# Linear-attention denominators kept by channel, statistics on ScalarE, keys turned earlier, and gating read from PSUM

## What was changed

The denominators of the attention are made by one product of a block-diagonal matrix of ones (`own_head`) with the 256 columns of query times key sum, so that they come out by channel and spread over each head's 8 channels; ScalarE adds the epsilon on the way out of PSUM and VectorE inverts 128x256 of them. Before, 128x32 were made by token, inverted, spread, transposed and copied. The key half is transposed ahead of the second scores, and ScalarE's list follows. The statistics of the attention's output come from accumulated sums of an Identity and a Square pass on ScalarE, in place of VectorE's statistics instructions; GpSimd divides the sum of squares by 128. `att_shift` moves one step earlier in VectorE's list. In the convolution the two unfolded halves stay in PSUM, and two multiplies of 256 elements read them there. The diff, cut to its core:

```diff
-CONSTS = 8
+CONSTS = 10
@@ kept_rstd (GpSimd; over_d holds 1/D)
+            squared = mean_var[:, first:first + n, 1]
+            if m == 1:
+                pool.tensor_tensor(squared, squared, over_d[:, 0:n], ALU.mult).then_inc(e_var, n)
+                pool.wait_ge(e_var, first + n)
-            pool.tensor_tensor(here, mean_var[:, first:first + n, 1], eps_tile[:, 0:n], ALU.add).then_inc(e_eps, n)
+            pool.tensor_tensor(here, squared, eps_tile[:, 0:n], ALU.add).then_inc(e_eps, n)
@@ buffers
-        out_c = scores_odd[:, 2 * PT:3 * PT]
-        den_wide, recip = spect_y[:, 0, 0:L], spect_y[:, 0, L:2 * L]
-        den = sb("den", [P, AT * HEADS])
+        den = spect_y[:, :, 0:L]
@@ TensorE
                 if m == 1 and k < 3:
                     pe.wait_ge(a_v, B)
-                    pe.wait_ge(a_recip_copied, B - 2 + k)
+                    pe.wait_ge(a_den_copied, min(B - 1 + k, B))
...
                 mm(pe, bank[1][:, L:2 * L], w_attn_sb[:, D:2 * D], normed_t[:, 0:L]).then_inc(a_proj, 1)
+                wait(pe, a_den_copied, b - 1)
...
                 pe.wait_ge(a_qz, b + 1)
-                wait(pe, a_y, b)
-                for t in range(AT):
-                    last = mm(pe, bank[2][:, 2 * P + t * HEADS:2 * P + (t + 1) * HEADS], qz[:, r, t * P:(t + 1) * P],
-                              head_of)
-                last.then_inc(a_den_mm, 1)
+                pe.wait_ge(a_v, min(b + 2, B))
+                wait(pe, a_den_copied, b)
+                if b == B - 1:
+                    pe.wait_ge(e_route, routed_to("is_top", 1, 0))
+                mm(pe, bank[0][:, L:2 * L], own_head, qz[:, r, :]).then_inc(a_den_mm, 1)
...
                 pe.wait_ge(a_state, b + 1)
+                wait(pe, a_y, b)
...
-            def att_recip(i, r):
-
-                b = 2 * i + r
-                pe.wait_ge(a_wide, b + 1)
-                pe.wait_ge(a_v, min(b + 3, B))
-                if b >= B - 2:
-                    pe.wait_ge(e_route, routed_to("is_top", 1, b - (B - 2)))
-                for t in range(AT):
-                    last = pe.transpose(bank[0][:, (2 + t) * P:(3 + t) * P], den_wide[:, t * P:(t + 1) * P], ident)
-                last.then_inc(a_recip, 1)
...
-            pipelined([(2, att_scores(0)), (0, att_out), (0, beside({14: turn_at(2)}, 2)), (1, att_recip), (4, att_turn),
-                       (1, att_values), (0, beside({13: turn_at(1)}, 2)), (2, att_scores(1)), (2, att_turn_keys),
+            pipelined([(2, att_scores(0)), (0, att_out), (0, beside({14: turn_at(2)}, 2)), (4, att_turn), (2, att_den),
+                       (1, att_values), (0, beside({13: turn_at(1)}, 2)), (2, att_turn_keys), (2, att_scores(1)),
                        (0, beside({12: gate_at(0), 13: gate_at(1), 14: opening, 15: closing}, 2)),
-                       (4, att_project), (2, att_state), (2, att_den),
+                       (4, att_project), (2, att_state),
                        (0, beside({11: turn_at(0), 13: first_rank}, 2))], B, 2, beside_batches)
@@ ScalarE
                 act.wait_ge(ln_a.turned, b + 1)
+                wait(act, a_den_mm, b - 1)
...
+            def att_stats(i, r):
+                b = 2 * i + r
+                act.wait_ge(a_added, b + 1)
+                wait(act, e_aggr, (TILES + b * AT) if b else 0)
+                for t in range(b * AT, (b + 1) * AT):
+                    act.activation(row_act[:, t % AT, 0:D], residual[:, t, :], ACT.Identity, scale=1.0 / D,
+                                   accum_out=mean_var[:, t, 0:1]).then_inc(e_mean, 1)
+                for t in range(b * AT, (b + 1) * AT):
+                    act.wait_ge(e_mean, t + 1)
+                    act.activation(row_act[:, t % AT, 0:D], residual[:, t, :], ACT.Square, bias=mean_var[:, t, 0:1], scale=-1.0,
+                                   accum_out=mean_var[:, t, 1:2]).then_inc(e_aggr, 1)
...
-            def att_wide(i, r):
-
-                b = 2 * i + r
-                act.wait_ge(a_den, 2 * b + 2)
-                wait(act, a_recip, b)
-                copy(act, den_wide.rearrange("p (h e) -> p h e", e=HD),
-                     den[:].unsqueeze(2).to_broadcast([P, AT * HEADS, HD])).then_inc(a_wide, 1)
-
-            def att_recip_copy(i, r):
-
-                b = 2 * i + r
-                act.wait_ge(a_recip, b + 1)
-                act.wait_ge(ln_a.turned, min(b + 4, B))
-                wait(act, a_y, b)
-                copy(act, recip, bank[0][:, L:2 * L]).then_inc(a_recip_copied, 1)
+            def att_den_copy(i, r):
+
+                b = 2 * i + r
+                act.wait_ge(a_den_mm, b + 1)
+                wait(act, a_y, b - 1)
+                act.activation(den[:, r, :], bank[0][:, L:2 * L], ACT.Identity, bias=held[:, 12:13]
+                               ).then_inc(a_den_copied, 1)
...
-            pipelined([(1, att_wide), (4, att_apply), (2, att_scores_copy(0)), (0, beside({14: third_keep}, 2)),
-                       (1, att_recip_copy), (0, beside({12: first_keep, 13: second_keep, 14: opening, 15: closing}, 2)),
-                       (4, att_normed), (2, att_scores_copy(1)), (2, att_k), (4, att_features), (4, att_v)], B, 2, {13: silu_table})
+            pipelined([(4, att_apply), (2, att_scores_copy(0)), (0, beside({14: third_keep}, 2)),
+                       (0, beside({12: first_keep, 13: second_keep, 14: opening, 15: closing}, 2)),
+                       (4, att_normed), (2, att_den_copy), (0, att_stats), (2, att_k), (2, att_scores_copy(1)), (4, att_features), (4, att_v)], B, 2, {13: silu_table})
@@ VectorE, first mixture (convolution)
             def gate(k):
                 dve.wait_ge(c_odd_copied, k + 1)
-                even = bank[6][:].rearrange("p (b h t) -> p b h t", b=2, h=2)[:, :, 0, :]
-                y = out_c.rearrange("p (b t) -> p b t", b=2)
-                dve.tensor_tensor(y[:, :, 0:P], even, out_odd, ALU.add).then_inc(c_unfolded, 1)
-                dve.tensor_tensor(y[:, :, L - 1:P - 1:-1], even, out_odd, ALU.subtract).then_inc(c_unfolded, 1)
-                dve.wait_ge(c_unfolded, 2 * (k + 1))
+                halves = bank[6][:].rearrange("p (b h t) -> p b h t", b=2, h=2)
+                even, late = halves[:, :, 0, :], halves[:, :, 1, :]
+                dve.tensor_tensor(late, even, out_odd, ALU.subtract).then_inc(c_unfolded, 1)
+                dve.wait_ge(c_unfolded, 2 * k + 1)
+                dve.tensor_tensor(even, even, out_odd, ALU.add).then_inc(c_unfolded, 1)
                 wait(dve, c_out, k)
                 dve.wait_ge(c_tap2, tapped(k + 1))
-                dve.tensor_tensor(gated[:], out_c, gates[:, bass.ds(k * PT, PT)], ALU.mult).then_inc(c_gated, 1)
+                g = gates[:, bass.ds(k * PT, PT)].rearrange("p (b t) -> p b t", b=2)
+                o = gated[:].rearrange("p (b t) -> p b t", b=2)
+                dve.tensor_tensor(o[:, :, L - 1:P - 1:-1], late, g[:, :, L - 1:P - 1:-1], ALU.mult).then_inc(c_gated_late, 1)
+                dve.wait_ge(c_unfolded, 2 * k + 2)
+                dve.tensor_tensor(o[:, :, 0:P], even, g[:, :, 0:P], ALU.mult).then_inc(c_gated, 1)
@@ VectorE, second mixture (attention)
             def att_den(i, r):
                 b = 2 * i + r
-                dve.wait_ge(a_den_mm, b + 1)
-                wait(dve, a_y, b)
-                dve.tensor_scalar(den[:], bank[2][:, 2 * P:2 * P + AT * HEADS], ATT_EPS, None, ALU.add
-                                  ).then_inc(a_den, 1)
-                dve.wait_ge(a_den, 2 * b + 1)
-                dve.reciprocal(den[:], den[:]).then_inc(a_den, 1)
+                dve.wait_ge(a_den_copied, b + 1)
+                dve.reciprocal(den[:, r, :], den[:, r, :]).then_inc(a_den, 1)
...
-                dve.wait_ge(a_recip_copied, b + 1)
+                dve.wait_ge(a_den, b + 1)
                 wait(dve, a_out, b - 1)
-                dve.tensor_tensor(att_yt[:, r, :], bank[2][:, 0:L], recip, ALU.mult).then_inc(a_y, 1)
+                dve.tensor_tensor(att_yt[:, r, :], bank[2][:, 0:L], den[:, r, :], ALU.mult).then_inc(a_y, 1)
...
-            def att_stats(i, r):
-                keep_stats(dve, 1, (2 * i + r) * AT, AT, a_added, 2 * i + r + 1)
-
...
-            pipelined([(1, att_den), (1, att_state), (0, beside({13: next_applies, 14: first_place}, 2)), (4, att_shift),
-                       (3, att_feature_sum), (3, att_first_by_head), (2, att_mask(0)), (0, att_add), (5, att_in), (0, att_stats), (3, att_k_sum),
+            pipelined([(1, att_state), (0, beside({13: next_applies, 14: first_place}, 2)),
+                       (3, att_feature_sum), (3, att_first_by_head), (2, att_mask(0)), (0, att_add), (5, att_in), (3, att_k_sum),
                        (0, beside({14: fourth_apply}, 2)), (1, att_divide), (2, att_mask(1)),
+                       (5, att_shift), (2, att_den),
```

More of the change, by code:

```diff
@@ L207, in hybrid_block @@
         stats_kept = sb("stats_kept", [P, PAIR, 6])
+        over_d = sb("over_d", [P, PAIR])
         eps_tile = sb("eps_tile", [P, TILES])
```

(8 more changed lines are left out.)

## The program it belongs to

```python
x = L0_attn_a_u                                    # (16, 256, 128)
x = x + attn_a(layernorm(x), ...)                  # gated long convolution
x = x + ffn(layernorm(x), ...)                     # shared expert + top-1 of 8 experts
x = x + attn_b(layernorm(x), w_attn, w_proj)       # causal linear attention, 16 heads of 8
x = x + ffn(layernorm(x), ...)                     # the same ffn again

# attn_a, its end:   y = irfft(rfft(v * x1) * rfft(k))[..., :l] + (v * x1) * filt_bias
#                    out = (y * x0) @ w_out + b_out
# attn_b, per head and token t:  q, k = elu(.) + 1
#   S_t = S_{t-1} + k_t v_t^T ;  z_t = z_{t-1} + k_t
#   y_t = (q_t @ S_t) / (q_t . z_t + 1e-6)
```

## The kernel as it stood

| what | value |
|---|---|
| time, median of 3 runs | 556.83 us (555.88 to 556.90) |
| the profiled execution | 554.25 us, span 552.4 us, mean granted TensorE clock 0.958 |
| busy, share of the span | PE 472.7 us (86%), DVE 363.8 (66%), POOL 341.8 (62%), ACT 270.4 (49%) |
| chain that ended last | PE 58%, issue 10%, DVE 10%, POOL 9%, ACT 9% |
| 60 to 100 us, in the convolution | busy PE 38.05, DVE 38.42, ACT 22.52, POOL 35.97 of 40 us |
| 300 to 380 us, in the attention | busy PE 76.85, DVE 61.56, ACT 56.57, POOL 73.58 of 80 us |

### One profiled run, no edit

One profiled execution on the slowest core, in us unless ns is written; L12 is line 12 of the kernel. 1 busy time (PEld: TensorE's weight loads), 2 busy tenths in 40 slices (PEclk: granted clock), 3 DMA queues, 4 the chain that ended last, 5 costly groups with the idle time before them and its releaser, 6 DMA issues.

```text
span 552.4 us, 12984 instructions
## 1 busy us (share of the span) xinstructions
PE 472.7 (86%) x3812; PEld 355.9 (64%) x3812; DVE 363.8 (66%) x1136; ACT 270.4 (49%) x736; POOL 341.8 (62%) x462
## 2 busy tenths in 40 slices
PE   3969999779869888897899999998886869888884
PEld 1636666656646888875566676666763656887862
DVE  7688999886555555536777777788765545554435
ACT  3545545653423444434777677667542513444430
POOL 4666998687540555543898999997467430555540
PEclk9989999998799999998999999999799789999997
DMA  8999920011111222224000000000001011222218
GB/s 274 318 389 405 404 108 1 1 39 48 36 44 34 75 77 79 73 62 127 1 2 2 2 3 1 3 3 2 16 30 53 31 48 29 76 77 74 73 60 280
DMA packets 37138, 47.77 MB, mean 86 GB/s; under 512 B 4202, under 2 KB 28267, under 8 KB 36942
## 3 DMA queue, kind: packets, MB, share of 16 engines
q1 hardware_dynamic: 31648, 35.90, 19.6%
q0 software_dynamic: 4544, 9.35, 5.0%
q10 hardware_dynamic: 878, 1.69, 1.1%
HBM read 18.05 MB, written 28.87 MB: 85 GB/s over the span
## 4 chain that ended last, share of the span: by engine, by line
PE 58%; issue 10%; DVE 10%; POOL 9%; ACT 9%; another core or an unknown queue 2%; DVEq 0%; ACTq 0%; DMA 0%; POOLq 0%
PE bank L805 54%; POOL scores_odd L719 2%; ACT silu_sh L1283 1%; POOL value_c L713 1%; POOL residual L726 1%; PE bank L311 1%; POOL spect_y L709 1%; PE bank L915 1%; DVE prod L1664 1%; ACT scores_odd L1258 1%; ACT wide L1258 1%; POOL spect_y L707 1%; POOL step_rstd L266 1%; ACT rows L1276 1%
## 5 line engine op out<-in xcount | busy, mean ns | idle before, releaser
L677 POOL DMA_INDIRECT routed<-row_out,row_token x78 | 75.8, 971 | 96.1 <-ACT row_out L1258 59.5
L805 PE MATMUL bank<-row_in_t,row_weights 128*128 128x128 f32 x624 | 85.1, 280 | 15.2 <-ACT row_in_t L1258 9.8
L805 PEld LDWEIGHTS bank<-row_in_t,row_weights 128*128 128x128 f32 x624 | 75.6, 191 | 20.7 <-ACT row_in_t L1258 12.5
L668 POOL DMA_INDIRECT sorted_rows<-rows,place x64 | 62.5, 977 | 35.7 <-issue 17.2
L1324 ACT ACTIVATE row_silu<-bank 128x256 f32<-128x256 f32 x78 | 30.2, 388 | 67.2 <-PE bank L805 46.6
L805 PE MATMUL bank<-wide,weights_sb 128*128 128x512 f32 x112 | 58.3, 662 | 0.0
L1716 DVE TENSOR_TENSOR row_act<-row_silu,bank 128x256 f32<-128x256 f32 x78 | 32.7, 420 | 38.7 <-ACT row_silu L1324 24.0
L1283 ACT ACTIVATE silu_sh<-bank 128x512 f32<-128x512 f32 x32 | 18.8, 594 | 70.7 <-PE bank L805 68.2
L805 PE MATMUL bank<-experts,row_act 128*128 x312 | 49.6, 282 | 1.3 <-ACT row_out L1258 1.3
L805 PE MATMUL bank<-weights_sb,prod 128*128 128x128 f32 x256 | 39.4, 306 | 13.1 <-DVE residual L1670 6.9
L1724 DVE TENSOR_SCALAR row_weights<-experts 128x512 f32 x78 | 33.6, 431 | 25.1 <-issue 23.5
(11 more groups left out here) (203 smaller groups left out, 1097.5 us busy)
## 6 DMA issues: line engine op xcount, KB each, us to landing
sorted_rows<-zeros SPq DMA_DIRECT2D x1, 17028.0 KB, 50.5
row_in<-sorted_rows SPq DMA_DIRECT2D x78, 64.5 KB
rows<-routed SPq DMA_DIRECT2D x8, 256.0 KB, 4.7
scores_odd<-routed SPq DMA_DIRECT2D x8, 256.0 KB, 5.7
out<-residual SPq DMA_DIRECT2D x8, 256.0 KB, 3.8
routed<-row_out,row_token POOLq DMA_INDIRECT x78
tables_sb<-tables SPq DMA_DIRECT2D x1, 1024.0 KB, 9.0
experts<-rt_gate SPq DMA_DIRECT2D x1, 1024.0 KB, 19.9
```

Source lines behind the costliest of these rows:

```text
L668: pool.indirect_dma_start(sorted_rows, bass.IndirectOffsetOnAxis(ap=place[:, t:t + 1].bitcast(U32), axis=0), rows[:, t, :], None).then_inc ...
L677: pool.indirect_dma_start(routed, bass.IndirectOffsetOnAxis(ap=row_token[:, r:r + 1].bitcast(U32), axis=0), row_out[:, r, :], None).then_i ...
L805: return pe.matmul(out_, lhsT, rhs, start=start, stop=stop, **kw)
```

## Expected

TensorE was taken to set the attention's pace, VectorE the convolution's. 3.5 us (0.25 over 14 batches) less 1.5 at the end plus 1.5 in the convolution gave 3.5 us off: 553.3 us, range 546.5 to 560.

## On the chip

Slower: a run takes 2.3% more time than it did.

The changed kernel takes 567.85 us (median of 10 runs, 564.15 to 572.40) against 555.54 us for the kernel before on the same chips (10 runs, 554.29 to 556.90). The ratio is 1.0226, with a 95% interval of 1.0193 to 1.0259: 12.3 us slower, where 553.3 us had been forecast. The profiled execution of the changed kernel took 570.0 us, with a span of 568.3 us against 552.4 us before. It is one of the longer runs of its kernel and that of the kernel before one of the shorter ones, so the traces lie 15.9 us apart where the medians lie 12.3 apart.

The account below looks back on a forecast made before the run.

Parts of the forecast that it names:

- The work of each engine: Attention, per batch: ScalarE from 5.76 to 7.1 us, VectorE from 6.13 to 6.9, GpSimd's 7.24 staying; wide reciprocal 1.8 to 2.1.
- TensorE could fall to about 7.75 us a batch, 0.45 less: Attention: fewer transposes and less waiting save at most 7 us over 16 batches; 0.25 us over 14 batches was counted.
- The end of the attention: Last part of the attention, where VectorE's routing ends the waits: 1.5 us of loss.
- The rival that was named: Attention: accumulating passes cost 0.2 us more each and wait, ScalarE needs over 8.4 us a batch: 560 us; slower 0.25.
- The gating: Convolution: two 256-element multiplies from PSUM replace one of two SBUF operands, 0.2 us less, 8 times, 1.5 us on VectorE.
- The key turn: Attention: keys turned ahead of the second scores remove most of the 0.3 us before the state product, each batch.

## Afterwards

### Why the prediction was wrong

The main cause of the measured 12.3 us is the new form of the attention's denominators: with them put back, `att_shift` back at its old place and the other parts of the change kept, the kernel took 554.05 us instead of 567.85. It costs in two ways. The denominator product was moved to the front of TensorE's list, ahead of the value matmuls, where its operand from GpSimd is not ready every second batch: these waits are 5.4 us of TensorE's idle time over twelve batches, and they are gone when the product stands later. And the reciprocal of 256 columns stands in VectorE's list ahead of work that TensorE waits for; that is seen in the traces, but what it costs by itself is not settled. With the reciprocal cut to 32 columns alone the kernel took 562.74 us, with the product placed later alone 566.52 us, with both 558.07 us. Of these three only the last is clear of the changed kernel's spread of 564.15 to 572.40 us.

- **The work of each engine** was forecast well for three of them. ScalarE was put at 7.1 us a batch and has 6.97; VectorE at 6.9 and has 7.16; the reciprocal at 1.8 to 2.1 us and takes 1.745. GpSimd's load was misread: the 7.24 us come from a batch without router statistics, and over twelve batches it had 7.63 us (91.61 / 12), only 0.12 below the 7.75 us to which a batch was to fall. The Trainium skill ("VectorE: DVE Perf Modes", Walkthrough: the 8-slice pipeline in each mode, First, the fixed hardware budget) says that the reciprocal is an iterative divide with a repeat count of 8 on the same pipe. The direction agrees: from 32 to 256 columns it grew by 1.392 us, 6.2 ns a column, where a multiply grew by 1.1 ns a column (0.408 us for 256 columns, 0.686 for 512). Taken as a factor on the time of a column the count would make it 8 (an estimate from that page's count); 5.7 was measured, and the measurement decides.
- **"TensorE could fall to about 7.75 us a batch, 0.45 less" is the step that failed.** It took the denominator product as the same work at the same cost (0.62 us for it now, 0.52 before) and never asked where it stands. Before, it was the last of TensorE's parts, and its operand was ready 6.9 us ahead of it. Now it stands ahead of the 2 us of value matmuls, behind which come the scores, their copies, GpSimd's masking and only then the next operand: by the order of the lists, a loop through four engines. GpSimd also makes the router's pair statistics every second batch just ahead of that operand (0.20, 0.54 and 1.01 us), and there TensorE waits 1.08 us. The 0.20 us are new, the division by 128 of the statistics on ScalarE; with the statistics on VectorE the wait was 0.75 us. A batch took 8.73 us, where 8.22 less 0.25, so 7.97, was counted on. With the short reciprocal, moving the product alone brought 105.42 us for twelve batches down to 99.08; with the full one, 104.81 to 100.95. In both cases a batch at a lower clock (10.79 us at 0.84 in the changed kernel) went with the waits.
- **The end of the attention** was put at 1.5 us of loss, "where VectorE's routing ends the waits". Losses do stand behind VectorE's work there, but the term was far too small: the last three batches grew by 7.0 us, from 29.5 to 36.5. 4.2 us of reciprocals lie on the chain, with waits of TensorE of up to 2.6 us behind them. TensorE's busy time rose by 3.0 us for about the same matmuls, at granted clocks of 0.85, 0.72 and 0.86, a mixture of its two levels of 2.4 and 1.2 GHz. The clock had no term in the sum. With the statistics on VectorE and the reciprocals still wide and on the chain, the three batches took 32.4 us at 0.89; with the reciprocal cut short, also 32.4 us at 0.89, and with the product moved as well 30.8 us at 1.00. So about 3 us of loss stand at the clock of before (0.88), and 4 more come with the lower one; what part the reciprocal has in either is open.
- **The rival that was named**, accumulating passes that cost 0.2 us more each and choke ScalarE, had its size right (0.200 and 0.194 us for each read of the accumulator) and its effect wrong. Four times 0.2 us on top of 7.1 makes 7.9 us, not the 8.4 that it named, and the reads partly run beside the next pass: 104.81 us held 83.59 of ScalarE's work. With the statistics back on VectorE the kernel took 567.14 us, the same. The kernel did end slower than the 560 us of this rival, but by another way.
- **The gating** went as forecast on VectorE: 1.686 us for the four operations (0.432 + 0.426 + 2 x 0.414) instead of 1.906 (1.075 + 0.417 + 0.414), 0.22 us less each time, where the prediction's own two rows give 0.24. The 1.5 us that were claimed did not show in the trace: the stage behind it ended 0.6 us earlier. **The key turn** was worth less than hoped: with the new gating and the early key turn as the only changes, a batch took 8.12 us instead of 8.22 and the kernel 553.39 instead of 555.68 us. The waits of 0.29 us for the key's copy are gone, but other short ones came: over twelve batches TensorE's idle time went from 3.5 to 2.7 us only.

### What to carry to other kernels

When a product is moved in an in-order list, ask first when its operand is ready and what now stands behind it; the same work at an earlier place can hold up all the matmuls behind it. An engine's busy time cannot say this: here TensorE was 90% busy and every other engine less, and a batch still took 0.5 us longer. A long operation on a half-idle engine is best placed behind the short ones that others wait for: here TensorE waited 1.3 us for a multiplication of 0.22 us that stood behind a reciprocal of 1.74. One such cost can hide another, so undo them together before one of them is called innocent. And look at the granted clock before a difference between two traces is put down to the edit: the last three batches took 36.5 us at 0.81 and 32.4 at 0.89 with the same reciprocals on the chain.

### What the runs showed of the hardware

- VectorE and GpSimd slow each other. On VectorE, the sum of two SBUF operands of 512 columns (the feature sum) took 0.69 us at 329.27 us, while GpSimd did small work, and 1.14 us at 321.16 and at 338.70 us, where it runs together with GpSimd's product of 0.73 us. In the kernel before it took 0.69 us each time. On GpSimd, the addition of 128x4 took 0.54 us beside that sum (329.48 us) and 0.20 in the kernel before. The Trainium skill ("GPSIMD Engine Reference", Specifications) says that GpSimd's SBUF interfaces are shared with VectorE, with contention when VectorE has two SBUF inputs; these rows agree.
- The changed kernel and those near it scatter more than the kernel before. Ten runs of it lie between 564.15 and 572.40 us (1.5%), ten of the kernel before between 554.29 and 556.90 (0.5%; of twenty later ones 19 lie between 552.67 and 557.34, and one took 546.25), and its longer runs have the lower mean granted clock (a span of 562.4 us at 0.957, one of 570.7 at 0.940). In the attention, the lower clock mostly shows in the traces with the most idle time of TensorE: in batches 0 to 12 it fell only with the waits of 1.08 us (0.84 in one batch), and not where the statistics on VectorE made them 0.75 us. But waits of up to 1.4 us, with the product moved later, went without a lower clock there. That the waits cause it was not tried by itself.
